# One slab after the other in every expert: a four-layer expert feed-forward stack, tile order and place of the weight rounding changed

## The chip, the cores and the metric

The kernel runs on one core of a Trainium2 chip. The time is device microseconds for one execution of the whole program, the median of three runs: 1418.71 us (1418.42 to 1420.74). TensorE (PE) multiplies, ScalarE (ACT) evaluates activations, VectorE (DVE) and GpSimd (POOL) do elementwise work and statistics, SyncE (SP) issues most transfers. PEld is TensorE's loading of weights.

## The reference, cut to what matters

```python
# x: (2, 8, 512, 256) float32; 8 experts, D = 256, F = 1024
x = x + L0(_gn(x), w1, b1, w2, b2)      # gelu tanh form, with biases
x = x + L1(_gn(x), wi, wo)              # gelu exact form
x = x + L2(_gn(x), wi, wo)
x = x + L3(_gn(x), w1, b1, w2, b2)
# one layer: every expert e has two slabs of 512 tokens x 256
h   = gelu(xn @ w1[e] + b1[e])          # 512 x 1024
out = h @ w2[e] + b2[e]                 # 512 x 256
# _gn: mean and variance over 4 groups; a group is one batch's two neighbouring slabs
```

L3 pairs slabs with experts in another way than the first three layers (slabs 2e and 2e+1 in place of e and e+8).

## The kernel before

A **group** g is one expert of one layer: g runs from 0 to 31 (`G` = 32, `LAST` = 31). Each group has two slabs (j = 0, 1) and eight blocks k of 128 hidden columns. A **tile** is one (g, j, k) for all 512 tokens; only the second slab of the last group is cut into two parts of 256 tokens. `TILES` lists all tiles in the order in which every engine goes through them; `tiles_of(g)` gives the order inside a group. i is a tile's place in its group, from 0 to 15.

Group 0 and the last group take all blocks of slab 0 first and then those of slab 1. Groups 1 to 30 take both slabs at each block: i = 2k + j.

To keep precision, every operand is held as a rounded part (`_hi`) and a remainder (`_lo`), and a product is three matmuls (hi·hi, hi·lo, lo·hi). A tile takes 12 of them: 6 in `hidden(n)` (lines 414 to 416, two halves c of D) and 6 in `second(n)` (lines 432 to 434). TensorE's program alternates `second(n - 3)` and `hidden(n)`: the second product runs three tiles behind the first (`LAG` = 3).

**Weights.** Each weight of a group comes in two halves: blocks 0 to 3 (half 0) and 4 to 7 (half 1). SP loads a half into `w1_raw` or `w2_raw`, ScalarE rounds it (`round_half`, line 530), GpSimd subtracts (`lo_part`, line 295), and TensorE may use it. There is one buffer for each half of hi and lo, so a half is rounded when the previous group has used it. ScalarE does this between the tiles' gelus: half 1 of w1 and of w2 after tiles 1 and 2 of the group itself; half 0 of the next group's w1 after tile 9 and of its w2 after tile 11 (in group 0 after tiles 12 and 14). TensorE waits for half 1 of w1 at the first tile with k = 4 and j = 0, and for half 1 of w2 at that tile's second product, three tiles later.

**GpSimd** runs a list written by hand, strictly in order. For each group g: the two `lo_part` of half 1, then normalisation of the two slabs of group g + 1 (`normalise`: lines 302, 307, 309 for each), then the two `lo_part` of half 0 of group g + 1. Into this list the group means and deviations (`group_means`, `group_deviations`) are placed, each with one reduction over partitions. In groups 6, 9, 13, 17, 21 and 24 `group_means` stands behind the two `lo_part` of half 1; in group 3 it stands ahead of them:

```python
            for g in range(G - 1):
                if g == 3:
                    group_means(0, 1)
                if g > 0:
                    lo_part(g, 1, w1_half, w1_rounded, w1_ready)
                    lo_part(g, 1, w2_half, w2_rounded, w2_ready)
```

**VectorE** makes each tile's `h_lo` (`low_hidden`, line 656) and, between tiles, adds a finished slab's product to the residual (`evict`, lines 669 and 671) and takes its statistics or, in the last layer, transposes it for the store (`finish_slab`, line 693). In groups 0, 1 and 2 it also takes statistics of later input slabs and transposes and copies them. Slab 0 of groups 1 to 30 is evicted in the next group at i = 0 and finished at i = 2, slab 1 at i = 1 and 3; slab 0 of group 0 and of the last group at i = 10 and 11 of the group itself.

Of the kernel before, what the change touches and what calls it, by code (L numbers as in the profile page):

```python
# [13 lines left out]
J = 2  # L14
# [5 lines left out]
K = F // P  # L20
# [8 lines left out]
LAST = G - 1  # L29
# [9 lines left out]
def tiles_of(g):  # L39

    if g == 0:
        return [(j, k, 0) for j in range(J) for k in range(K)]
    if g == LAST:
        return [(0, k, 0) for k in range(K)] + [(1, k, part) for part in (1, 2) for k in range(K)]
    return [(j, k, 0) for k in range(K) for j in range(J)]


TILES = [(g, j, k, part) for g in range(G) for j, k, part in tiles_of(g)]  # L50
# [9 lines left out]
def output_slab(g, j):  # L60
    layer, e = divmod(g, E)
    return 2 * e + j if layer in (0, LAYERS - 1) else e + E * j


def conv_layers(nc, x, w1s, b1s, w2s, b2s, out):
# [8 lines left out]
    with ctx:  # L74
# [437 lines left out]
        @block.scalar  # L512
        def _(act):
            def gelu(n):
                g, j, k, part = TILES[n]
                t0, t1 = TOKENS[part]
                layer, e = divmod(g, E)
                bias = 0.0
                if layer in BIASED:
                    at = (BIASED[layer] * E + e) * K + k  # L520
                    bias = b1_cols[:, at:at + 1]
                o = hid_ps[:, n % LAG, 0:t1 - t0]
                act.wait_ge(hid_done, n + 1)
                nc.scalar.activation(h_hi[:, n % LAG, 0:t1 - t0], o, GELUS[layer], bias=bias)  # L524
                nc.scalar.activation(o, o, GELUS[layer], bias=bias).then_inc(gelu_done, 1)  # L525

            def round_half(g, h, half_of, loaded, rounded):
                raw, hi, _ = half_of(h)
                act.wait_ge(loaded[h], 16 * (g + 1))
                nc.scalar.activation(hi, raw, ACT.Copy).then_inc(rounded, 1)  # L530

            def keep_rows(i):
                act.wait_ge(rows_turned, i + 1)
                for c in range(C):
                    op = nc.scalar.activation(x0[:, i, c * N:(c + 1) * N], out_ps[:, i, c, :], ACT.Copy)
                op.then_inc(rows_kept, 1)

            for i, b in enumerate(b1s):
                act.dma_start(b1_rows[i * E * K:(i + 1) * E * K, :],
                              b.rearrange("e (k p) -> (e k) p", p=P)).then_inc(bias_loaded, 16)  # L540
            for i, b in enumerate(b2s):
                act.dma_start(b2_rows[i * E:(i + 1) * E, :], b).then_inc(bias_loaded, 16)

            act.wait_ge(exponent_set, 1)
            nc.scalar.activation(act_first[:, :], minus_half[:, 0, 0:1], GELUS[0])
            keep_rows(0)
            round_half(0, 0, w1_half, w1_loaded, w1_rounded)
            keep_rows(1)
            round_half(0, 0, w2_half, w2_loaded, w2_rounded)
            act.wait_ge(bias_turned, 1)  # L550
            n1, n2 = 2 * E * K, 2 * E * C
            nc.scalar.activation(b1_cols[:, :], bias_ps[:, 0:n1], ACT.Copy)
            nc.scalar.activation(b2_cols[:, :], bias_ps[:, n1:n1 + n2], ACT.Copy).then_inc(bias_ready, 1)
            act.wait_ge(bias_ready, 1)
            for n in range(len(TILES)):
                g = TILES[n][0]
                i = n - PER * g
                gelu(n)
                if g == 0 and i == 0:
                    round_half(0, 1, w1_half, w1_loaded, w1_rounded)  # L560
                if g == 0 and i == 2:
                    round_half(0, 1, w2_half, w2_loaded, w2_rounded)

                if g > 0 and i == 1:
                    round_half(g, 1, w1_half, w1_loaded, w1_rounded)
                if g > 0 and i == 2:
                    act.wait_ge(out_done, C * J * g)
                    round_half(g, 1, w2_half, w2_loaded, w2_rounded)
                if g < LAST and i == (12 if g == 0 else 9):
                    act.wait_ge(hid_done, PLACE[g, 1, HALF - 1] + 1)  # L570
                    round_half(g + 1, 0, w1_half, w1_loaded, w1_rounded)
                if g < LAST and i == (14 if g == 0 else 11):
                    act.wait_ge(w2_used, g + 1)
                    round_half(g + 1, 0, w2_half, w2_loaded, w2_rounded)

            act.wait_ge(y_turned, J * E + 1)
            for q in range(1, Q, 2):
                act.dma_start(out_v[output_slab(LAST, 1), q, :, T // 2:T, :],
                              blocks[q * B:(q + 1) * B, 1, T // 2:T, :]).then_inc(y_stored[1], 16)
# [3 lines left out]
        def _(dve):  # L583
            def statistics(chunks, mv, done):
                dve.drain()
                for c in range(C):
                    nc.vector.bn_stats(bn[:, c, :], chunks[c])  # L587
                dve.drain()  # L588
                nc.vector.bn_aggr(mv, bn[:, :, :]).then_inc(done, 1)
# [26 lines left out]
            def keep_x(slab):  # L616
                dve.drain()
                nc.vector.tensor_copy(resid[:, slab, :], x0[:, slab, :])
# [54 lines left out]
            def evict(g, j):  # L673
                for c in range(C):
                    add = add_out(g, j, c)
                add.then_inc(acc_free[j], 1)

            def finish_slab(g, j):
                slab = output_slab(g, j)
                if g // E < LAYERS - 1:  # L680
                    statistics([resid[:, slab, c * N:(c + 1) * N] for c in range(C)],
                               r_mv[:, slab // E, slab % E, :], r_stats)
                else:
                    dve.drain()
                    if g > E * (LAYERS - 1):
                        dve.wait_ge(y_stored[j], 16 * Q * (g - E * (LAYERS - 1)))
                    for c in range(C):
                        op = turn_y(slab, j, c)
                    op.then_inc(y_turned, 1)
# [52 lines left out]
            for n in range(len(TILES)):  # L742
                g = TILES[n][0]
                i = n - PER * g
                low_hidden(n)
                if g == 0:
                    if i == 0:
                        x_deviations(1)
                    if i == 1:
                        turn_x(2)  # L750
                        x_variances(1)
                    if i == 3:
                        turn_x(3)
                    if i == 4:
                        keep_x(0)
                        keep_x(1)
                    if i in (5, 6, 9, 12):
                        x_statistics({5: 4, 6: 5, 9: 6, 12: 7}[i])
                    if i in (7, 8):
                        turn_x(i - 3)  # L760
                        keep_x(i - 5)
                    if i in (13, 14):
                        turn_x(i - 7)
                if g in (1, 2):
                    m = 4 * (g + 1)
                    if i in (4, 5):
                        x_statistics(m + i - 4)
                    if i in (6, 8):
                        turn_x(m + i // 2 - 3)
                    if i in (7, 9):  # L770
                        keep_x(2 * (g + 1) + i // 2 - 3)
                    if i in (10, 11):
                        x_statistics(m + i - 8)
                    if i in (12, 13):
                        turn_x(m + i - 10)
                if g == 0 and i == 15:
                    x_deviations(2)
                if g == 1 and i == 3:
                    x_variances(2)
                if g > 0:  # L780
                    if g - 1 > 0 and i == 0:
                        evict(g - 1, 0)
                    if i == 1:
                        evict(g - 1, 1)
                    if g - 1 > 0 and i == 2:
                        finish_slab(g - 1, 0)
                    if i == 3:
                        finish_slab(g - 1, 1)
                if g in (0, LAST) and i == 10:
                    evict(g, 0)  # L790
                if g in (0, LAST) and i == 11:
                    finish_slab(g, 0)
                if g == LAST and i == 18:
                    dve.wait_ge(y_stored[1], 16 * Q * (E - 1))
                    finish_part(1)
# [26 lines left out]
```

## Time and profile before

| | |
|---|---|
| median of three runs | 1418.71 us |
| the profiled execution | 1418.32 us |
| its span, first to last instruction | 1416.5 us |
| TensorE busy | 1407.0 us (99%) |
| ScalarE busy | 734.3 us (52%) |
| GpSimd busy | 629.3 us (44%) |
| VectorE busy | 587.8 us (41%) |
| mean granted TensorE clock | 0.999 |

The profiled execution's time is 1.8 us more than its span: that part lies ahead of the first instruction and behind the last. Busy matmuls overlap, so TensorE's share is read with the starts of its matmuls, not alone. A timeline row gives the start in us from the span's start, the duration in us, engine, line, operation, tiles and count, and in brackets the idle time ahead of it and what ended it.

### The profile page before, as it was taken

How to read it: one execution, taken by the hardware profiler on the slowest of the kernel's cores; microseconds unless marked ns; L12 is line 12 of the kernel's file. 1: busy time of each engine (PE TensorE's matmuls, PEld its weight loads, DVE VectorE, ACT ScalarE, POOL GpSimd, SP SyncE). 2: the span in 40 equal slices, each digit the busy share in tenths (PEclk: the TensorE clock that was granted, in tenths of full speed). 3: DMA queues.
4: the chain of work that ended last, by engine and by line, in shares of the span. 5: the costliest groups of instructions: out<-in, count | busy, mean ns of one | idle time of the engine just before them, and what ended most of it. 6: DMA issues, size and time to landing. Idle time of an engine off the chain costs nothing.

```text
span 1416.5 us, 16167 instructions
## 1 busy us (share of the span) xinstructions
PE 1407.0 (99%) x6311; PEld 1169.4 (83%) x6311; DVE 587.8 (41%) x943; ACT 734.3 (52%) x1178; POOL 629.3 (44%) x411
## 2 busy tenths in 40 slices
PE   8999999999999999999999999999999999999998
PEld 7888888888888888888888888888888888888888
DVE  7767444334443244442344433444324444234443
ACT  4555555555555454454544544545545555555554
POOL 5445273354625454254542554515544473354420
PEclk9999999999999999999999999999999999999999
DMA  9541011111121111111211101111111331232311
GB/s 233 112 104 61 30 60 60 31 30 60 60 60 31 55 50 44 60 46 44 60 33 57 60 30 60 45 45 60 38 53 30 89 90 46 73 90 70 80 31 31
DMA packets 115181, 85.02 MB, mean 60 GB/s; under 512 B 65552, under 2 KB 98464, under 8 KB 115104
## 3 DMA queue, kind: packets, MB, share of 16 engines
q1 hardware_dynamic: 114368, 83.77, 21.6%
q8 instruction: 50, 0.82, 0.2%
q10 hardware_dynamic: 736, 0.21, 0.1%
q14 instruction: 27, 0.22, 0.1%
HBM read 75.58 MB, written 8.39 MB: 59 GB/s over the span
## 4 chain that ended last, share of the span: by engine, by line
PE 98%; SPq 1%; DVE 0%; DMA 0%; DVEq 0%; issue 0%
PE out_ps L432 16%; PE out_ps L434 16%; PE out_ps L433 16%; PE hid_ps L414 16%; PE hid_ps L416 16%; PE hid_ps L415 16%; SPq L214 1%; DMA resid<-x 0%; DVE x_dev L632 0%; SPq L197 0%; DVE blocks L693 0%; SPq L219 0%; DVE bn L587 0%; SPq L204 0%; DVEq L588 0%
## 5 line engine op out<-in xcount | busy, mean ns | idle before, releaser
L656 DVE TENSOR_TENSOR h_lo<-hid_ps,h_hi 128x512 fp32r<-128x512 f32 (+1 forms) x520 | 354.9, 682 | 803.4 <-ACT hid_ps L525 803.4
L295 POOL TENSOR_TENSOR w_lo<-w_raw,w_hi 128x1024 fp32r<-128x1024 f32 x127 | 307.6, 2427 | 496.2 <-ACT w_hi L530 492.4
L414 PE MATMUL hid_ps<-xn_hi,w_hi 128*128 128x512 f32 (+1 forms) x1040 | 401.6, 386 | 1.6 <-DVE w_lo L723 1.4
L432 PE MATMUL out_ps<-h_hi,w_hi 128*128 128x512 f32 (+1 forms) x1040 | 401.5, 386 | 0.3 <-DVE h_lo L656 0.3
L416 PE MATMUL hid_ps<-xn_hi,w_lo 128*128 128x512 f32 (+1 forms) x1040 | 401.2, 386 | 0.0
L433 PE MATMUL out_ps<-h_lo,w_hi 128*128 128x512 f32 (+1 forms) x1040 | 401.2, 386 | 0.0
L415 PE MATMUL hid_ps<-xn_lo,w_hi 128*128 128x512 f32 (+1 forms) x1040 | 401.2, 386 | 0.0
L434 PE MATMUL out_ps<-h_hi,w_lo 128*128 128x512 f32 (+1 forms) x1040 | 401.2, 386 | 0.0
L524 ACT ACTIVATE h_hi<-hid_ps,b_cols 128x512 fp32r<-128x512 f32 (+1 forms) x264 | 178.8, 677 | 316.6 <-PE hid_ps L416 316.6
L524 ACT ACTIVATE h_hi<-hid_ps 128x512 fp32r<-128x512 f32 x256 | 153.2, 598 | 351.8 <-PE hid_ps L416 351.8
L414 PEld LDWEIGHTS hid_ps<-xn_hi,w_hi 128*128 128x128 f32 x1040 | 195.4, 188 | 41.4 <-DVE xn_lo L736 2.2
L432 PEld LDWEIGHTS out_ps<-h_hi,w_hi 128*128 128x128 f32 x1040 | 195.4, 188 | 39.5 <-issue 0.3
L416 PEld LDWEIGHTS hid_ps<-xn_hi,w_lo 128*128 128x128 f32 x1040 | 195.4, 188 | 39.4
L434 PEld LDWEIGHTS out_ps<-h_hi,w_lo 128*128 128x128 f32 x1040 | 195.4, 188 | 39.3
L415 PEld LDWEIGHTS hid_ps<-xn_lo,w_hi 128*128 128x128 f32 x1040 | 195.4, 188 | 39.2
L433 PEld LDWEIGHTS out_ps<-h_lo,w_hi 128*128 128x128 f32 x1040 | 195.4, 188 | 39.0
L525 ACT ACTIVATE hid_ps<-hid_ps,b_cols 128x512 f32<-128x512 f32 (+1 forms) x264 | 168.9, 640 | 0.0
L309 POOL TENSOR_TENSOR xn_lo<-x_cur,xn_hi 128x1024 fp32r<-128x1024 f32 x63 | 151.1, 2398 | 9.3
L525 ACT ACTIVATE hid_ps<-hid_ps 128x512 f32<-128x512 f32 x256 | 152.1, 594 | 0.0
L530 ACT ACTIVATE w_hi<-w_raw 128x1024 fp32r<-128x1024 f32 x128 | 140.0, 1094 | 0.0
L302 POOL TENSOR_SCALAR x_cur<-resid,neg_mean,rstd 128x1024 f32<-128x1024 f32 x56 | 67.4, 1203 | 11.7 <-issue 11.7
L587 DVE BATCH_NORM_STATS2 bn<-resid 128x6 f32<-128x512 f32 x108 | 69.5, 686 | 5.6 <-issue 0.4
(72 smaller groups left out, 308.1 us busy)
## 6 DMA issues: line engine op xcount, KB each, us to landing
w_raw<-w SPq DMA_DIRECT2D x128, 512.0 KB, 4.0
out<-blocks SPq DMA_DIRECT2D x60, 128.0 KB, 2.5
resid<-x SPq DMA_DIRECT2D x24, 128.0 KB, 4.6
blocks<-x SPq DMA_DIRECT2D x24, 128.0 KB, 3.5
blocks<-x SPq DMA_DIRECT2D x2, 512.0 KB, 4.3
x<-x SPq DMA_DIRECT2D x8, 128.0 KB, 4.8
out<-blocks SPq DMA_DIRECT2D x6, 64.0 KB, 1.8
out<-blocks ACTq DMA_DIRECT2D x2, 64.0 KB, 2.2
```

What stands on the lines that cost most here:

```text
L295: nc.gpsimd.tensor_tensor(lo, raw, hi.bitcast(F32), ALU.subtract).then_inc(ready, 1)
L309: nc.gpsimd.tensor_tensor(xn_lo[:, g % 2, j, :], x_cur[:, :], xn_hi[:, g % 2, j, :].bitcast(F32), ALU.subtract).then_inc(xn_ready, 1)
L414: nc.tensor.matmul(o, w1_hi[:, c, cols], hi, start=(c == 0), stop=False)
L415: nc.tensor.matmul(o, w1_hi[:, c, cols], lo, start=False, stop=False)
L416: mm = nc.tensor.matmul(o, w1_lo[:, c, cols], hi, start=False, stop=(c == C - 1))
L432: nc.tensor.matmul(o, w2_hi[:, k, c, :], hi, start=(k == 0), stop=False)
L433: nc.tensor.matmul(o, w2_hi[:, k, c, :], lo, start=False, stop=False)
L434: mm = nc.tensor.matmul(o, w2_lo[:, k, c, :], hi, start=False, stop=(k == K - 1))
L524: nc.scalar.activation(h_hi[:, n % LAG, 0:t1 - t0], o, GELUS[layer], bias=bias)
L525: nc.scalar.activation(o, o, GELUS[layer], bias=bias).then_inc(gelu_done, 1)
L530: nc.scalar.activation(hi, raw, ACT.Copy).then_inc(rounded, 1)
L656: nc.vector.tensor_tensor(h_lo[:, n % LAG, 0:t1 - t0], hid_ps[:, n % LAG, 0:t1 - t0], h_hi[:, n % LAG, 0:t1 - t0].bitcast(F32), ALU.subtra ...
```

## The change

In groups 1 to 30 the tiles are taken slab by slab, as in groups 0 and 31: i = 8j + k. Half 0 of the next group's w1 and w2 is rounded after tiles 12 and 14 in all groups. Slab 0 is evicted and finished at i = 10 and 11 of its own group in all groups. GpSimd's list, the loads and the stores are as before.

```diff
-    if g == 0:
-        return [(j, k, 0) for j in range(J) for k in range(K)]
     if g == LAST:
         return [(0, k, 0) for k in range(K)] + [(1, k, part) for part in (1, 2) for k in range(K)]
-    return [(j, k, 0) for k in range(K) for j in range(J)]
+    return [(j, k, 0) for j in range(J) for k in range(K)]
...
-                if g < LAST and i == (12 if g == 0 else 9):
+                if g < LAST and i == 12:
                     act.wait_ge(hid_done, PLACE[g, 1, HALF - 1] + 1)
                     round_half(g + 1, 0, w1_half, w1_loaded, w1_rounded)
-                if g < LAST and i == (14 if g == 0 else 11):
+                if g < LAST and i == 14:
                     act.wait_ge(w2_used, g + 1)
                     round_half(g + 1, 0, w2_half, w2_loaded, w2_rounded)
...
                 if g > 0:
-                    if g - 1 > 0 and i == 0:
-                        evict(g - 1, 0)
                     if i == 1:
                         evict(g - 1, 1)
-                    if g - 1 > 0 and i == 2:
-                        finish_slab(g - 1, 0)
                     if i == 3:
                         finish_slab(g - 1, 1)
-                if g in (0, LAST) and i == 10:
+                if i == 10:
                     evict(g, 0)
-                if g in (0, LAST) and i == 11:
+                if i == 11:
                     finish_slab(g, 0)
```

## Rows read from the trace of the kernel before

**Rows 1.** Busy time, share of the span and instructions of each engine.

```profile
PE 1407.0 (99%) x6311; PEld 1169.4 (83%) x6311; DVE 587.8 (41%) x943; ACT 734.3 (52%) x1178; POOL 629.3 (44%) x411
```

**Rows 2.** TensorE's waits: tile, line, releaser, total us, times, longest.

```profile
PE hid_ps L471 <- POOL resid L287: 2.0, 1, 2.0
PE hid_ps L414 <- DVE w_lo L723: 1.4, 1, 1.4
...
PE hid_ps L414 <- DVE xn_lo L736: 0.2, 1, 0.2
```

**Rows 3.** Timeline of TensorE: first matmuls of second products, in groups 0 and 2/3.

```profile
23.83 0.39 PE L432 MATMUL out_ps<-h_hi,w_hi 128*128 128x512 f32 x1
...
51.03 0.39 PE L432 MATMUL out_ps<-h_hi,w_hi 128*128 128x512 f32 x1
...
143.99 0.39 PE L432 MATMUL out_ps<-h_hi,w_hi 128*128 128x512 f32 x1
...
154.87 0.39 PE L432 MATMUL out_ps<-h_hi,w_hi 128*128 128x512 f32 x1
```

**Rows 4.** Timeline of TensorE: `hidden` of tiles 4 and 8 of group 3, tile 0 of group 4.

```profile
156.23 0.39 PE L414 MATMUL hid_ps<-xn_hi,w_hi 128*128 128x512 f32 x1
...
167.11 0.39 PE L414 MATMUL hid_ps<-xn_hi,w_hi 128*128 128x512 f32 x1
...
188.88 0.40 PE L414 MATMUL hid_ps<-xn_hi,w_hi 128*128 128x512 f32 x1
```

**Rows 5.** Timeline of GpSimd from the end of group 2 through group 3.

```profile
135.67 2.43 POOL L295 TENSOR_TENSOR w_lo<-w_raw,w_hi 128x1024 fp32r<-128x1024 f32 x1 [2.79 <-ACT w_hi L530]
138.05 0.19 POOL L319 COPY g_mv<-x_mv 128x16 f32<-128x16 f32 x1
...
152.93 0.19 POOL L324 TENSOR_TENSOR g_tot<-g_sum 128x4 f32<-128x4 f32 x1 [7.48 <-issue]
...
154.82 4.78 POOL L295 TENSOR_TENSOR w_lo<-w_raw,w_hi 128x1024 fp32r<-128x1024 f32 x2
...
186.15 4.78 POOL L295 TENSOR_TENSOR w_lo<-w_raw,w_hi 128x1024 fp32r<-128x1024 f32 x2
```

**Rows 6.** Timeline of ScalarE in group 2: w2 rounding behind tile 11, gelu of tile 14.

```profile
134.47 1.12 ACT L530 ACTIVATE w_hi<-w_raw 128x1024 fp32r<-128x1024 f32 x1
...
142.06 0.65 ACT L525 ACTIVATE hid_ps<-hid_ps,b_cols 128x512 f32<-128x512 f32 x1
```

**Rows 7.** Timeline of GpSimd in group 24: the shortest first half of `group_means`.

```profile
1072.71 0.20 POOL L319 COPY g_mv<-r_mv 128x16 f32<-128x16 f32 x1 [1.60 <-DVE r_mv L589]
...
1086.71 0.19 POOL L324 TENSOR_TENSOR g_tot<-g_sum 128x4 f32<-128x4 f32 x1 [7.18 <-issue]
```

**Rows 8.** Timeline of the last group: GpSimd's half 1 of w1, TensorE's tile 4.

```profile
1370.51 2.42 POOL L295 TENSOR_TENSOR w_lo<-w_raw,w_hi 128x1024 fp32r<-128x1024 f32 x1 [13.81 <-ACT w_hi L530]
...
1374.82 0.39 PE L414 MATMUL hid_ps<-xn_hi,w_hi 128*128 128x512 f32 x1
```

**Rows 9.** Timeline: VectorE in groups 0 and 1, TensorE's second product of tile 12.

```profile
47.20 1.40 DVE L669 SCALAR_TENSOR_TENSOR resid<-out_ps,b_cols,resid 128x512 f32<-128x512 f32 x2
...
88.34 0.69 DVE L656 TENSOR_TENSOR h_lo<-hid_ps,h_hi 128x512 fp32r<-128x512 f32 x1 [1.24 <-ACT hid_ps L525]
...
91.06 0.69 DVE L656 TENSOR_TENSOR h_lo<-hid_ps,h_hi 128x512 fp32r<-128x512 f32 x1 [0.37 <-ACT hid_ps L525]
...
97.75 0.39 PE L432 MATMUL out_ps<-h_hi,w_hi 128*128 128x512 f32 x1
```

**Rows 10.** TensorE's last matmul, then stretches: engines' busy us, granted clock (PEclk), DMA.

```profile
1411.55 0.28 PE L434 MATMUL out_ps<-h_hi,w_lo 128*128 128x256 f32 x1
...
1412.00:1414.00 2.00, 0.00 (x0) 0.00 (x0) 1.26 (x3) 0.00 (x0) 0.00 (x0) 0.94 0.00 0
1414.00:1416.50 2.50, 0.00 (x0) 0.00 (x0) 0.00 (x0) 0.00 (x0) 0.00 (x0) 0.50 0.51 105
```

## The prediction

> **What bounds the kernel now.** I read the page's busy times first: TensorE is busy 99% of the span, no other engine above 52% [rows 1]. Busy matmuls overlap, so the second view is TensorE's waits: there are six entries, of 2.0, 1.4 and, down to the last, 0.2 us, 4.8 us in all, and by the timeline all six lie in the first 23 us [rows 2]. The third is the timeline of its matmuls. In group 0 the second product of one tile starts at 23.83 and that of the tile ten places later at 51.03: 27.20 us for 120 matmuls, 226.7 ns each. In groups 2 and 3, 143.99 to 154.87 are four tiles: 10.88 us for 48, again 226.7 ns [rows 3]. So the kernel is a row of matmuls at a fixed spacing, 2.72 us a tile, 43.53 us a group of 16 tiles, and the other engines only have to be in time. The change can lengthen the run by making TensorE wait; to shorten it there is almost nothing to remove.
>
> **No work is added or removed.** Matmuls, weight loads, roundings, subtractions, evictions, transfers keep their number and shape. Group 0 already goes slab by slab and has the same 226.7 ns as the interleaved groups [rows 3], so the order by itself is worth nothing. What changes is when each thing is needed and when it is made; I go through these deadlines.
>
> **Half 1 of w1 is needed earlier.** TensorE waits for it at k = 4, j = 0: tile 8 before, tile 4 after, 4 x 2.72 = 10.9 us earlier. When it is made is not changed (ScalarE behind tile 1, then GpSimd). In an ordinary group that is still in time: the last group already has this order in its first slab, there GpSimd ends at 1370.51 + 2.42 = 1372.93 and tile 4 starts at 1374.82, 1.89 us to spare [rows 8]. So groups 1, 2 and 4 to 30 cost nothing here; the cover is GpSimd being free when ScalarE has rounded, and if it comes 2 us late, the wait begins. Half 1 of w2 is needed three tiles behind that, GpSimd makes it directly after: 2.4 us later against 6.8 us, covered.
>
> **Group 3 is not ordinary.** There the group means stand ahead of the two subtractions of half 1 in GpSimd's list. Before, w1's half 1 starts at 154.82 (the row holds two equal instructions, 4.78 us, so the first ends at 157.21) [rows 5], and tile 8 starts at 167.11: 9.9 us to spare. Tile 4 starts at 156.23 [rows 4]. Even with nothing else moved, that would be 1.0 us too late.
>
> **And the means start later.** GpSimd reaches them when it has done half 0 of group 3's w2, and that now waits for ScalarE behind tile 14 of group 2, not tile 11. Before, the rounding starts at 134.47, the subtraction 1.20 us later at 135.67 and ends at 138.05 where the means begin [rows 5, 6]. Tile 14's second gelu starts at 142.06; the one ahead of the old rounding began 0.57 us before it (the rounding follows its gelu that closely), so the new rounding starts at 142.63, the subtraction at 143.83, and the means at 143.83 + 2.38 = 146.21, three tiles (8.16 us) later than before. All input statistics, which the means wait for, are done by then: VectorE takes the last at tile 11 of group 2, by group 1's row for that tile and one group's 43.53 us at some 138 us with the eviction ahead of it [rows 9].
>
> The means take 138.05 to 154.82, 16.77 us [rows 5]. So w1's half 1 starts at 162.98 and ends at 165.37. TensorE, which would start tile 4 at 156.23 [rows 4], stands still for 9.1 us; 0.1 for the signal makes 9.2. Behind the waiting matmul in TensorE's queue stand the second products of tiles 2 and 3 and all that follows, so nothing fills the hole, and ScalarE and VectorE run dry too. The bounds: of the 16.77, copy to first sum is 14.88 here and 14.00 in the shortest of the others [rows 5, 7], so the wait is 8.3 at least; above, 9.3 with a signal twice as long.
>
> **What is late next.** GpSimd keeps its 8.16 us of delay through group 3: half 0 of group 4's w1 moves from 186.15 to 194.3 and ends at 196.7 [rows 5]. Tile 0 of group 4, 188.88 before [rows 4], moves to 198.1. That is 1.4 us in time, so the wait is paid once. ScalarE's later roundings are early enough elsewhere: group 0 rounds behind tiles 12 and 14 today, and TensorE has no wait at the start of group 1 [rows 2]. The groups with means behind half 1 start their chain at the same tile as before.
>
> **The clock.** After the last matmul (1411.55 + 0.28) the granted clock is 0.94 over 1412 to 1414 and 0.50 after it: 1.2 in place of 2.4 GHz while TensorE stands [rows 10]. A wait of 9 us will then also bring the clock down, and the first tiles behind it run at half speed. No row shows a rise after such a wait. Lower end nothing; upper end, half speed for as long as the wait lasted, which loses half of 9.2, 4.6 us. I take 2.0, nearer to the middle than to nothing, as the fall itself is shown. The Trainium skill says the same in TensorE: Matmul & The Clock Gate (Part 1: The HAM clock gate): the slow clock is the resting state, and activity releases it. By that rule the sum below holds the 2.0, without it 2.0 less; the trace agrees with the fall and has no row for the rise.
>
> **Eviction moved to tiles 10 and 11.** In groups 3 to 30 a tile's 2.72 us hold its low part (0.69) and either the eviction (1.40) or the statistics (1.66, below), and slab 0's bank is needed only in the next group: nothing. In groups 1 and 2 it also takes input statistics there. Today tile 10 starts at 88.34 and VectorE is free 0.37 before 91.06, at 90.69, so low part plus statistics take 2.35, the statistics alone 1.66 [rows 9]. With eviction's 1.40 it is free at 92.09; tile 11 with its statistics and the finish's own takes 2.35 + 1.66, to 96.10; the low part of tile 12 ends at 96.79. Its second product starts at 97.75 [rows 9]: 1.0 us to spare. Nothing, and if this estimate is 2 us short, 1 us in each of two groups. In the other direction, the early tiles 0 and 2 lose their eviction, and no TensorE wait stands on it today [rows 2]. SP's list is unchanged; its weight loads in it wait for GpSimd's half 0, so they issue up to 8.2 us later, and are needed over 20 us after that.
>
> **Sum.** 1418.3 (the profiled execution) + 9.2 + 2.0 = 1429.5. The profiled execution is 0.4 below the median of the runs, so 1429.9 against 1418.71: 0.8% slower.
>
> **Rivals.**
> *Not slower: the hole in group 3 is covered.* Place: GpSimd in group 3. It needs the means to take 16.77 - 9.1 = 7.6 us when they run later, with less of VectorE's input work beside them. Then about 1418.7. Against it: copy to first sum alone takes 14.0 us in its shortest run [rows 7], where VectorE has no input work. 0.06.
> *Faster: the new order lets matmuls follow closer.* 30 groups have 5760 matmuls; with the wait paid, it decides from 11.2 us / 5760 = 1.9 ns each, and 3 ns would give 1412.6. Group 0's spacing, equal to a tenth of a nanosecond, speaks against [rows 3]. 0.03.
> *Every group waits.* If half 1 of w1 comes later than in the last group by more than 1.89 us, 29 more groups pay: 0.5 us each gives 1444. For: the slack is under a tile. Against: the part of the chain ahead of it is untouched. 0.04.
> *VectorE late in groups 1 and 2, or group 4 waits as well:* 2 to 8 us more, 1434 to 1438. 0.05.
>
> **How the numbers follow.** The forecast, one wait in group 3 with a clock loss between its ends, has 0.82. Its own range: 1418.7 + 8.3 = 1427.0 to 1418.7 + 9.3 + 4.6 = 1432.6; with 1 us each way for the semaphores and the small edges, 1426.0 to 1433.6. The cases outside hold 0.18, so this is the range. 0.2% of this kernel, 2.8 us, is about what a measurement can tell from no change. Faster 0.03; same 0.06; slower 0.91.
>
> **What would show it.** In the trace after: one wait of TensorE at line 414 for GpSimd's `w_lo`, 9 us, near 156 us; GpSimd's copy to `g_mv` at 146.2 and w1's half 1 at 163.0; granted clock below 1 in the stretch from 156 to 170; matmul spacing 226.7 ns elsewhere; tile 0 of group 4 with no wait. The prediction is wrong if that wait is missing or much shorter, if waits stand at tile 4 of many groups, or if the spacing has changed.

## The result and the profile after

The changed kernel takes 1430.01 us (median of six runs, 1428.73 to 1430.81) against 1418.62 us before in the same comparison: ratio 1.0078, 95% interval 1.0068 to 1.0089. It is 0.8% slower; 1429.9 was forecast. Of the ten executions of the kernel of e7 below one took 5180.49 us, with its matmuls 0.84 us apart in place of 0.23, for a reason that no run here shows; it is left out of e7's ratio. The profiled execution of the changed kernel has a span of 1428.4 us, 11.9 more than before. The line numbers of the changed kernel are two lower around the places of interest: 412 to 414 are `hidden`, 430 to 432 `second`, 293 is `lo_part`.

The page of the kernel after: span, busy times, and the granted clock (PEclk, TensorE's share of its full 2.4 GHz, in tenths, where 9 is 90% or more) in 40 slices of the span.

```profile
span 1428.4 us, 16167 instructions
...
PE 1410.3 (99%) x6311; PEld 1171.3 (82%) x6311; DVE 586.4 (41%) x943; ACT 734.4 (51%) x1178; POOL 629.1 (44%) x411
...
PEclk9999899999999999999999999999999999999999
```

The same work, in as many instructions [rows 1], and one slice, the fifth, in which the clock is under 90%. A shorter fall hides in the first slice (0.66 over 10 to 15 us); it costs nothing, as TensorE comes to the place of interest, at 156 us, on time. TensorE's waits in the kernel after:

```profile
PE hid_ps L412 <- POOL w_lo L293: 9.4, 1, 9.4
PE hid_ps L469 <- POOL resid L285: 2.0, 1, 2.0
```

The first of these was not there before [rows 2]: one wait, for GpSimd's weight subtraction. The others in the list lie in the start, among them the only one for `h_lo`, 0.3 us at 20.34 us. Its place, in the timeline of TensorE after (start, duration):

```profile
155.96 0.39 PE L432 MATMUL out_ps<-h_hi,w_lo 128*128 128x512 f32 x1
165.79 0.79 PE L412 MATMUL hid_ps<-xn_hi,w_hi 128*128 128x512 f32 x1 [9.44 <-POOL w_lo L293]
166.38 0.63 PE L413 MATMUL hid_ps<-xn_lo,w_hi 128*128 128x512 f32 x1
166.81 0.63 PE L414 MATMUL hid_ps<-xn_hi,w_lo 128*128 128x512 f32 x1
...
170.59 0.40 PE L432 MATMUL out_ps<-h_hi,w_lo 128*128 128x512 f32 x1
170.82 0.40 PE L412 MATMUL hid_ps<-xn_hi,w_hi 128*128 128x512 f32 x1
...
200.78 0.39 PE L412 MATMUL hid_ps<-xn_hi,w_hi 128*128 128x512 f32 x1
```

This is tile 4 of group 3, which started at 156.23 before [rows 4]. From 155.96 to 165.79 are 9.83 us where 0.23 is the spacing: 9.60 lost (the list counts from the end of the matmul ahead, so it shows less). The 12 matmuls from 165.79 to 170.82 take 5.03 us where 12 x 0.2267 = 2.72 is usual: 2.31 more. Together 11.9, the whole difference of the spans. The last row is tile 0 of group 4, 11.9 later than before [rows 4], and from 210 us to 1390 us the matmuls start 226.67 ns apart on average (5206 of them), as before [rows 3].

What TensorE waited for, in the timeline of GpSimd after:

```profile
143.79 2.43 POOL L293 TENSOR_TENSOR w_lo<-w_raw,w_hi 128x1024 fp32r<-128x1024 f32 x1 [3.11 <-ACT w_hi L528]
146.16 0.19 POOL L317 COPY g_mv<-x_mv 128x16 f32<-128x16 f32 x1
...
161.51 0.19 POOL L322 TENSOR_TENSOR g_tot<-g_sum 128x4 f32<-128x4 f32 x1 [7.72 <-issue]
...
163.40 4.71 POOL L293 TENSOR_TENSOR w_lo<-w_raw,w_hi 128x1024 fp32r<-128x1024 f32 x2
...
194.56 2.40 POOL L293 TENSOR_TENSOR w_lo<-w_raw,w_hi 128x1024 fp32r<-128x1024 f32 x1
```

Against [rows 5], all is 8.1 us later up to the means (138.05 to 146.16), and the means take 17.24 us in place of 16.77. The stretches of the kernel after around the wait (engines' busy us with counts, granted clock, share of DMA):

```profile
158.00:160.00 2.00, 0.00 (x0) 0.00 (x0) 0.57 (x2) 0.00 (x0) 0.00 (x0) 1.00 0.00 0
160.00:162.00 2.00, 0.00 (x0) 0.00 (x0) 0.00 (x0) 0.00 (x0) 0.32 (x2) 0.57 0.00 0
162.00:164.00 2.00, 0.00 (x0) 0.00 (x0) 0.00 (x0) 0.00 (x0) 1.43 (x6) 0.50 0.00 0
...
168.00:170.00 2.00, 2.00 (x6) 1.52 (x5) 0.00 (x0) 1.24 (x2) 0.10 (x1) 0.50 0.64 188
170.00:172.00 2.00, 2.00 (x9) 1.60 (x9) 0.69 (x1) 0.00 (x0) 0.00 (x0) 0.87 0.68 230
```

The clock falls to its lower level (0.50, 1.2 GHz) while TensorE stands, as it did after the last matmul of the kernel before [rows 10], and comes back to 2.4 GHz at about 170.5 us, with the eleventh of the matmuls behind the wait.

### The profile page after: what moved, and what is told of

It reads as the page before. It is cut to its first block, busy times and chain, and to the rows that moved or that the text cites. A ratio compares the mean times of both kernels' runs of the same rounds, so it can differ in the third digit from the quotient of the medians.

```text
span 1428.4 us, 16167 instructions
## 1 busy us (share of the span) xinstructions
PE 1410.3 (99%) x6311; PEld 1171.3 (82%) x6311; DVE 586.4 (41%) x943; ACT 734.4 (51%) x1178; POOL 629.1 (44%) x411
## 4 chain that ended last, share of the span: by engine, by line
PE 96%; issue 1%; SPq 1%; POOLq 1%; POOL 0%; DVE 0%; DMA 0%; ACT 0%; DVEq 0%
PE out_ps L430 16%; PE hid_ps L412 16%; PE out_ps L431 16%; PE out_ps L432 16%; PE hid_ps L414 16%; PE hid_ps L413 16%; SPq L212 1%; POOLq L321 1%; POOL w_lo L293 0%; DMA resid<-x 0%; POOLq L318 0%; SPq L195 0%; ACT w_hi L528 0%; DVE blocks L691 0%; DVE x_dev L630 0%
```

## The experiments

The theory: the loss is one meeting of two moved edges. Group 2 rounds half 0 of the next w2 three tiles later, so GpSimd reaches group 3's means 8.2 us later; and group 3 needs half 1 of w1 four tiles earlier. The rivals: a small cost in every group; the order of group 3 alone; the place of the means in GpSimd's list.

Three kernels choose which groups go slab by slab. Against the kernel before:

```diff
+BY_SLAB = set(range(LAST)) - {2, 3}      # e1; e2: - {3}; e3: - {2}
...
-    if g == 0:
+    if g in BY_SLAB:
         return [(j, k, 0) for j in range(J) for k in range(K)]
...
-                if g < LAST and i == (12 if g == 0 else 9):
+                if g < LAST and i == (12 if g in BY_SLAB else 9):
...
-                if g < LAST and i == (14 if g == 0 else 11):
+                if g < LAST and i == (14 if g in BY_SLAB else 11):
...
-                    if g - 1 > 0 and i == 0:
+                    if g - 1 not in BY_SLAB and i == 0:
...
-                if g in (0, LAST) and i == 10:
+                if (g in BY_SLAB or g == LAST) and i == 10:
```

`finish_slab` follows `evict` in the same way at i = 2 and 11.

### e1: all of the change but groups 2 and 3

> All of the change except in groups 2 and 3, which stay interleaved with the earlier rounding and eviction. Theory (the whole loss comes from one meeting in group 3: group 2 rounds later, so the means start later, and group 3 needs half 1 earlier): no wait of TensorE behind the first 25 us, clock 1.00, 1418.6 us, within 1 us of the kernel before. Rival (the slab order or the earlier need of half 1 costs a little in every group): 28 of 30 groups still pay, 11.4 x 28/30 = 10.6 us more, 1429.2. Rival (VectorE late in group 1): a wait of up to 1 us for h_lo near 97 us.

Measured: 1418.4 us against 1418.54, ratio 0.9997 [0.9987, 1.0006]; span 1416.7. TensorE's list of waits has only entries of the start, none for `h_lo` in the steady stretch. So 28 groups in the new order, with the earlier need of half 1, the later roundings and the moved evictions, cost nothing that can be measured: the rival of a small cost in each group is out, and so is VectorE late in group 1.

### e2: all of the change but group 3

> All of the change except in group 3, which stays interleaved (half 1 needed at tile 8, 167 us). Theory: GpSimd is still 8.2 us behind from group 2's later rounding, w1's half 1 is ready at 165.8 and tile 8 does not wait, but the delay then reaches tile 0 of group 4 (188.9): its w1 half 0 ends at 197.0, a wait of 8.1 us with a clock loss of 2.3, 1418.6 + 10.4 = 1429.0. Rival (group 3's own order is the cause, and taking it back takes the loss away): 1418.6.

Measured: 1428.11 us, ratio 1.0066 [1.0051, 1.0081]. Group 3 goes back to the old order and most of the loss stays, 9.6 of 11.4 us; it only moves to the next group. The timeline of TensorE in this kernel at tile 0 of group 4 (`hidden` is line 415 here, `lo_part` 296):

```profile
188.69 0.39 PE L435 MATMUL out_ps<-h_hi,w_lo 128*128 128x512 f32 x1
196.17 0.77 PE L415 MATMUL hid_ps<-xn_hi,w_hi 128*128 128x512 f32 x1 [7.09 <-POOL w_lo L296]
...
201.33 0.39 PE L415 MATMUL hid_ps<-xn_hi,w_hi 128*128 128x512 f32 x1
```

The gap is 7.48 - 0.23 = 7.25 us, and the 12 matmuls from 196.17 to 201.33 take 5.16, 2.44 too many: 9.7. The wait is 0.9 shorter than expected: in this run the means take 16.25 us, not 17.24. The rival (group 3's order is the cause) is out: GpSimd's delay, made in group 2, is owed by whoever needs GpSimd next.

### e3: all of the change but group 2

> All of the change except in group 2, which stays interleaved with its roundings behind tiles 9 and 11. Theory: the means start at 138.05 as before, w1's half 1 of group 3 ends at 157.2 against a need at 156.2: a wait of 1.0 to 1.5 us at tile 4 of group 3, no fall of the clock, 1419.6 to 1420.1. Rival (the earlier need in group 3 is by itself most of the loss): over 1425. Rival (group 2's rounding is all of it): 1418.6.

Measured: 1419.53 us against 1418.54, ratio 1.0006 [0.9996, 1.0015]; span 1417.6. In TensorE's list of waits of this kernel, and in its timeline at tile 4 of group 3:

```profile
PE hid_ps L415 <- POOL w_lo L296: 0.8, 1, 0.8
...
156.01 0.39 PE L435 MATMUL out_ps<-h_hi,w_lo 128*128 128x512 f32 x1
157.18 0.50 PE L415 MATMUL hid_ps<-xn_hi,w_hi 128*128 128x512 f32 x1 [0.78 <-POOL w_lo L296]
```

The time alone would not tell 1.0 us from nothing; the wait does. GpSimd's copy stands at 138.05 again, tile 4 of group 3 starts at 157.18, and the matmul ahead of it at 156.01: 1.17 - 0.23 = 0.9 us lost, at full clock. So of the 9.6 us in the changed kernel about one belongs to the earlier need in group 3, and the rest to the later rounding in group 2.

### e4: TensorE kept busy through the wait

```diff
             def hidden(n):
                 g, j, k, part = TILES[n]
+                if (g, j, k) == (3, 0, HALF):
+                    for _ in range(38):
+                        nc.tensor.matmul(small_ps[:, :], w1_hi[:, 0, 0:P], xn_hi[:, 1, 0, 0:N], start=True, stop=True)
```

> The changed kernel, with 38 matmuls of 512 columns whose result nobody reads (into the small bank) ahead of tile 4 of group 3, where TensorE waits. At 226.7 ns they fill 8.6 of the 9.6 us and leave a wait of about 1 us. Theory (2.3 us of the loss are the clock that fell in the wait): granted clock 1.00 throughout, matmuls behind the wait 227 ns apart, 1430.0 - 2.3 = 1427.7. Rival (the slow start behind the wait is a cost of restarting, whatever the clock): 1430.0. Rival (the added matmuls hold up GpSimd's reduction or come on top): over 1430.

Measured: 1427.43 us; ratio 1.0062 [1.0047, 1.0077]. The timeline of TensorE in this kernel, with GpSimd's row for half 1 ahead of it (`hidden` is lines 415 to 417 here):

```profile
162.73 4.79 POOL L293 TENSOR_TENSOR w_lo<-w_raw,w_hi 128x1024 fp32r<-128x1024 f32 x2
...
156.37 8.77 PE L401 MATMUL small_ps<-xn_hi,w_hi 128*128 128x512 f32 x38
165.18 0.50 PE L415 MATMUL hid_ps<-xn_hi,w_hi 128*128 128x512 f32 x1
165.51 0.39 PE L416 MATMUL hid_ps<-xn_lo,w_hi 128*128 128x512 f32 x1
165.75 0.40 PE L417 MATMUL hid_ps<-xn_hi,w_lo 128*128 128x512 f32 x1
```

Useless work makes the kernel faster by 1430.01 - 1427.43 = 2.6 us than standing still (the two were timed in different comparisons; beside the kernel before they are 11.4 and 8.9 slower). Granted clock 1.00 through the place of the wait; behind the first matmul the spacing is 0.23 to 0.24 in place of 0.43. Not all of the gain is the clock's. The spans differ by 2.8 us, and 0.6 of it lies ahead: half 1 starts at 162.73 in place of 163.40, because the means took 16.39 us in this execution and not 17.24, so tile 4 starts at 165.18 in place of 165.79. Whether the added matmuls have to do with that is not shown: without them, with TensorE at its usual work, the means took 16.14 (e1) to 16.77 us (before). Behind the wait the 12 matmuls take 2.85 us in place of 5.03, so the clock's share is 2.2; 0.13 over 2.72 is left at full clock. The rest, the wait, stays.

### e5: the means behind half 1, as in the other groups

```diff
-                if g == 3:
-                    group_means(0, 1)
                 if g > 0:
                     lo_part(g, 1, w1_half, w1_rounded, w1_ready)
                     lo_part(g, 1, w2_half, w2_rounded, w2_ready)
+                if g == 3:
+                    group_means(0, 1)
```

> The changed kernel, with group 3's means behind the two subtractions of half 1 in GpSimd's list, as in the other groups with means. Theory: tile 4 of group 3 does not wait, but means, deviations and both normalisations then start at 156.9 and take 17.2 + 16.5 + 10.1, and half 0 of group 4's w1 ends at about 203.0 against a need at 188.8: one wait of 14.2 us at tile 0 of group 4, 2.3 for the clock, 1418.6 + 16.5 = 1435.1. Rival (the place ahead of the subtractions is what costs, and the usual place is free): 1418.6.

Measured: 1432.87 us, ratio 1.0102 [1.0087, 1.0117], slower than the changed kernel. The place is as expected, the size 2.2 us less. The timeline of TensorE here, tile 0 of group 4:

```profile
188.72 0.39 PE L432 MATMUL out_ps<-h_hi,w_lo 128*128 128x512 f32 x1
201.53 0.77 PE L412 MATMUL hid_ps<-xn_hi,w_hi 128*128 128x512 f32 x1 [12.42 <-POOL w_lo L293]
...
205.97 0.39 PE L412 MATMUL hid_ps<-xn_hi,w_hi 128*128 128x512 f32 x1
```

12.6 us of wait where 14.2 were expected: from the copy at 157.18 to half 0 of w1 at 199.05 GpSimd takes 41.9 us, not 43.8. And 4.44 - 2.72 = 1.7 us of clock. Putting the reduction where it looks harmless is the worse place: its result is needed too.

### e6: half 1 of w1 rounded one tile later

Against e1:

```diff
-                if g > 0 and i == 1:
+                if g > 0 and i == 2:
                     round_half(g, 1, w1_half, w1_loaded, w1_rounded)
```

> The kernel of e1 (all of the change but groups 2 and 3), with w1's half 1 rounded behind tile 2 in place of tile 1 in every group, 2.72 us later. It measures the 1.89 us to spare at tile 4 that the prediction read from the last group. Theory: each of the 29 groups that go slab by slab waits 2.72 - 1.89 = 0.8 us at tile 4 (in the two layers with the shorter gelu about 0.65), 20 to 24 us in all, 1439 to 1443, clock 1.00. Rival (ordinary groups have room to spare, the change uses up none of it): 1418.6.

Measured: 1444.7 us, ratio 1.0185 [1.0168, 1.0202], a little over the expected range. TensorE's list of waits here:

```profile
PE hid_ps L415 <- POOL w_lo L296: 17.5, 29, 0.7
```

Exactly 29 waits. The span is 26.1 us over e1's, 0.90 a group; the list shows 0.60 of it each. It counts from the end of the matmul ahead (0.39 long, where the next one usually starts after 0.23), which leaves out 0.16: in group 5 the matmuls ahead and behind stand 1.08 apart (244.63 and 245.71), 0.85 over the spacing, for 0.69 listed. By the starts the 29 waits come to 22.1 us, inside the expected 20 to 24. The other 4.0 us, 0.14 a group, are the start behind a wait, which I had not counted: in group 5 the next matmul follows after 0.34 in place of 0.23. The slack that the prediction read from the last group is real, and much the same everywhere (lost by the starts: 0.85 in the groups with the longer gelu, 0.70 in those with the shorter, 0.62 in group 1): 2.7 us of delay in a place that looks idle (GpSimd is 44% busy) costs 26 us.

### e7: the whole change, the means taken off GpSimd

```diff
-        X_JOBS = [(0, 1, 0, 2), (1, 2, 0, 2), (0, 2, 2, 4)]
-        X_JOB_STATS = [2, 4, 8]
+        X_JOBS = [(0, 1, 0, 2), (1, 2, 0, 2), (0, 2, 2, 4), (0, 2, 4, 8)]
+        X_JOB_STATS = [2, 4, 8, 16]
...
-                if g == 3:
-                    group_means(0, 1)
...
-                    group_deviations(1)
+                    x_deviation(3)
...
-                if n in (3, PER + 3):
-                    spread_vars({3: 1, PER + 3: 2}[n])
+                if n in (3, PER + 3, 3 * PER + 3):
+                    spread_vars({3: 1, PER + 3: 2, 3 * PER + 3: 3}[n])
...
-                if n in (2, 14):
-                    spread_means({2: 1, 14: 2}[n])
+                if n in (2, 14, 2 * PER + 14):
+                    spread_means({2: 1, 14: 2, 2 * PER + 14: 3}[n])
...
+                if g == 2 and i == 15:
+                    x_deviations(3)
+                if g == 3 and i == 3:
+                    x_variances(3)
```

> All of the change, in all groups. Only the means and deviations that stand in group 3 of GpSimd's list are taken away from it: VectorE and TensorE make them in two small matmuls, as they already do for the other half of the input statistics. Theory: GpSimd is free when ScalarE has rounded half 1 in group 3, tile 4 has the usual 1.9 us to spare, nothing waits; the two small matmuls cost about 0.15 us each: 1418.6 + 0.3 = 1418.9, clock 1.00. Rival (order or deadlines cost something in other groups that the single long wait hides): more than 1421.

Measured: 1418.84 us against 1418.36, ratio 1.0003 [0.9993, 1.0012]. Every group in the new order, and the loss is gone. Its timeline comes from one further execution:

> The kernel of e7 once more, for its profile alone. Theory: no wait of TensorE behind the first 25 us, tile 4 of group 3 starts at 156.2 with w1's half 1 ready at about 154.4, and between the tiles of groups 2 and 3 two small matmuls at about 0.15 us each; span 1416.9. Rival (something waits and something else is given back): a wait in the list of TensorE's waits near 156 or 189 us.

Measured: 1419.53 us beside 1418.81 of the kernel before; span 1417.7. No wait for `w_lo` of GpSimd in the list. GpSimd in group 3 (timeline of this kernel):

```profile
152.93 2.40 POOL L293 TENSOR_TENSOR w_lo<-w_raw,w_hi 128x1024 fp32r<-128x1024 f32 x1 [5.88 <-ACT w_hi L526]
155.75 2.42 POOL L293 TENSOR_TENSOR w_lo<-w_raw,w_hi 128x1024 fp32r<-128x1024 f32 x1 [0.41 <-ACT w_hi L526]
158.91 1.02 POOL L353 TENSOR_TENSOR rstd<-x_var,minus_half 128x4 f32<-128x4 f32 x1 [0.74 <-DVE x_var L647]
```

Half 1 of w1 is ready at 155.33, 10.4 us ahead of the changed kernel's 165.7 (expected was 154.4; GpSimd's half 0 of group 3's w2 stands 0.8 us later here than in the changed kernel), and one small power takes the place of two reductions. No version here beats the kernel before: that one has no wait in the steady stretch to give back.

## Why the prediction was right, point by point

**What bounds the kernel, and what the order is worth by itself.** Right: the spacing is 226.67 ns in the new order, and e1 and e7 are level with the kernel before. The rival that matmuls follow closer has no support.

**The need of half 1 in ordinary groups.** Right, 1.89 us to spare was read from the last group; in the kernel after, group 4 has its half 1 at 207.35 + 2.41 = 209.76, four tiles behind its start (200.78 + 10.88) are 211.66: 1.90. e6 shows that this is all there is.

**The means start later.** Right to 0.05 us: 146.21 forecast, 146.16 measured. e3 shows that without this the wait is 0.9 us.

**The wait in group 3.** Place and cause right, size off by 0.4 us: 9.2 forecast, 9.6 measured, because the means took 17.24 us. That term lay just outside the bounds I gave it (8.3 to 9.3). Where the means stand ahead of half 1 the traces have them at 16.14 (e1), 16.25 (e2), 16.39 (e4), 16.69 (e3), 16.77 (before) and 17.24 us (after) for the same instructions; the bound had been taken from one shorter stretch and nothing longer. What makes them differ is open. The 0.1 for the signal had no row behind it; e3, where GpSimd ends at about 157.1 and TensorE starts at 157.18, has less.

**What is late next.** Group 4's w1 half 0 ends at 196.96 (forecast 196.7), and tile 0 starts at 200.78, so 3.8 us to spare, not 1.4: I had put tile 0 at 198.1, without the clock loss (2.3), which helps here, and with a wait that was 0.4 shorter. e2 shows the other side: without group 3's wait the same delay stops group 4.

**The clock.** Right that it falls and that the first tiles pay; 2.0 forecast, 2.31 lost in the trace, 2.2 of it the clock's by e4. But the 2.0 was chosen between two ends and worked out from no row, so that it came this close is luck. The Trainium skill states in TensorE: Matmul & The Clock Gate (Part 1: The HAM clock gate) that activity releases the slow clock. The trace now agrees in both directions: 0.50 while TensorE stands, 1.00 again from about 170.5 us with matmuls running. The upper end that I had set, half speed for as long as the wait lasted, was not the right measure: see below.

**VectorE in group 1.** The forecast put the end of tile 12's low part at 96.79 against a need at 97.75 [rows 9]. After, it starts at 95.76, takes 0.64, and the product starts at 97.71: 1.3 us to spare in place of 1.0. The price that I gave this rival was added up wrongly: 2 to 8 us over 1429.9 are 1432 to 1438, not 1434 to 1438.

The two sizes that were off, 0.4 and 0.3, are both on the long side: the spans differ by 11.9 where 11.2 was the sum. The medians differ by 1430.01 - 1418.62 = 11.4. That the forecast, 1429.9, is only 0.1 from the median is partly luck: the profiled execution took 1430.19 us, 0.7 over the sum of 1429.5, but the median lies 0.2 under it and not the 0.4 over it that I had added. The six executions range over 2.1 us.

## What to carry to other kernels

When a kernel is one engine at a fixed spacing, an edit that adds no work is priced by deadlines: for each product, when it is made, when it is needed, before and after, with the one group that is built differently looked at by itself. A delay on an engine that runs a list in order doesn't belong to the group that made it; moving the long instruction in the list (e5) or easing the group that waits (e2) hands it on, and only taking the work away (e7) or the delay back (e1, and e3 but for 0.9 us) removes it. A mean share of 44% says nothing on this: the slack was about 1.9 us in the ordinary groups and negative in one.

## What the runs showed of the hardware

The clock's loss did not grow with the wait. Waits of 9.6, 7.3 and 12.6 us (after, e2, e5) cost 2.31, 2.44 and 1.7 us behind them. The loss goes with how long the lower clock lasted once TensorE ran again, until about 170.5, 201.2 and 205.0 us, which is 4.7, 5.0 and 3.4 us: about half of that each time. Short waits did not bring the clock down: e6's 29 waits, of 0.7 us at most in the list, left a mean granted clock of 0.999, but each cost some 0.3 us more than the list shows, 0.14 of it behind the wait.

GpSimd's reduction over partitions shows as 0.44 us of work, with idle time of about 7 us on either side that the profile puts down to no one: from the copy to the first sum are 15.35 us in the kernel after (146.16 to 161.51), 14.88 before [rows 5]. Whoever counts only the busy time finds a free GpSimd where TensorE waits 9 us for it.
